# Four filler matmuls instead of nine ahead of the turned exponentials of a linear attention, none behind them

**Profiler page.** The page is one execution under the profiler, slowest core; times in us unless marked ns, Lnnn a source line. Parts: engine busy times, 40 slices in busy tenths (PEclk is TensorE's granted clock), DMA queues, the critical chain, the costliest instruction groups (busy, mean ns, idle before and its releaser), DMA issues.

```text
span 121.8 us, 2827 instructions; the slowest of 8 cores (120.2 to 121.8 us)
## 1 busy us (share of the span) xinstructions
PE 112.0 (92%) x1064; PEld 100.1 (82%) x1065; DVE 71.0 (58%) x256; ACT 63.0 (52%) x184; POOL 27.4 (22%) x54
## 2 busy tenths in 40 slices
PE   6999997999999999996999999977789998999992
PEld 6988895999987798895799956666779987899991
DVE  2268276525577688444479984977864765332141
ACT  4025803684437899890067266742800443485650
POOL 5167907192003000200770006201001003000000
PEclk9999999999999999959999999999999999999999
DMA  2779999999999997200000000000000000000000
GB/s 46 182 165 322 205 281 355 372 320 308 346 392 320 308 338 292 89 5 0 0 5 0 3 0 3 5 0 0 0 5 0 0 0 0 0 5 3 0 0 24
DMA packets 4048, 14.31 MB, mean 117 GB/s; under 512 B 577, under 2 KB 1730, under 8 KB 3394
## 3 DMA queue, kind: packets, MB, share of 16 engines
q1 hardware_dynamic: 4034, 14.13, 36.6%
HBM read 14.06 MB, written 0.07 MB: 116 GB/s over the span
## 4 chain that ended last, share of the span: by engine, by line
PE 76%; DVE 15%; issue 4%; ACT 1%; another core or an unknown queue 1%; POOL 1%; POOLq 1%; DVEq 0%; ACTq 0%
PE bank L1548 15%; PE bank L1567 12%; PE bank L1460 11%; PE bank L1338 5%; PE bank L1325 5%; PE bank L1474 4%; PE bank L1301 3%; PE bank L1292 2%; DVE rinv L878 2%; DVE negmb L869 2%; PE bank L1391 1%; PE bank L1256 1%; PE bank L1442 1%; DVE bn L763 1%; PE bank L1261 1%
## 5 line engine op out<-in xcount | busy, mean ns | idle before, releaser
L1460 PE MATMUL bank<-ones 128*128 128x128 f32 x148 | 23.5, 307 | 1.1 <-POOL ones L405 1.1
L1460 PEld LDWEIGHTS bank<-ones 128*128 128x128 f32 x148 | 21.6, 222 | 1.1 <-POOL ones L405 1.1
L1548 PE MATMUL bank<-xnT,moe 128*128 128x128 f32 x160 | 21.8, 278 | 0.3 <-DVE xnT L790 0.3
L1548 PEld LDWEIGHTS bank<-xnT,moe 128*128 128x128 f32 x160 | 19.5, 192 | 0.7 <-DVE xnT L790 0.7
L663 ACT ACTIVATE hs<-bank,moe 128x128 f32<-128x128 f32 x48 | 13.9, 368 | 8.3 <-PE bank L1548 8.3
L1567 PE MATMUL bank<-moe,hs 128*128 128x128 f32 x120 | 16.6, 278 | 0.0
L1567 PEld LDWEIGHTS bank<-moe,hs 128*128 128x128 f32 x120 | 14.8, 192 | 0.4
L399 POOL TENSOR_TENSOR rstd<-veps,neghalf 128x1 f32<-128x1 f32 x7 | 3.9, 558 | 39.6 <-DVE veps L776 33.8
L1021 DVE SCALAR_TENSOR_TENSOR acc<-bank,wgt,acc 128x128 f32<-128x128 f32 x16 | 5.6, 348 | 10.3 <-PE bank L1567 10.1
L514 ACT ACTIVATE early<-bank 128x384 f32<-128x384 f32 (+2 forms) x10 | 4.7, 479 | 5.9 <-PE bank L1717 1.7
L1474 PE MATMUL bank<-early 128*128 128x128 f32 x48 | 6.6, 281 | 0.0
(11 more groups left out here) (328 smaller groups left out, 218.3 us busy)
## 6 DMA issues: line engine op xcount, KB each, us to landing
moe<-moe_in SPq DMA_DIRECT2D x4, 1028.0 KB, 15.6
moe<-moe_in SPq DMA_DIRECT2D x4, 768.0 KB, 17.3
moe<-moe_in SPq DMA_DIRECT2D x4, 514.0 KB, 11.6
params<-params_in SPq DMA_DIRECT2D x1, 1100.0 KB, 12.1
params<-params_in SPq DMA_DIRECT2D x1, 802.0 KB, 6.9
params<-params_in SPq DMA_DIRECT2D x1, 768.0 KB, 10.5
params<-params_in SPq DMA_DIRECT2D x1, 455.0 KB, 4.1
early<-gens_in SPq DMA_DIRECT2D x1, 384.0 KB, 4.2
```

Of the source, the lines that this page charges most:

```text
L1460: mm(bank[ps][:, 0:128], ones[:], ones[:], start=True, stop=True)
L1548: last = mm(dst, expert(m, e)[:, cols], xnT[:, n], start=True, stop=True)
```

**Timings so far.**

- time, median of 3 runs: 123.7 us (123.68 to 137.59)
- the profiled execution's own time: 123.53 us
- span of its slowest core (core 4): 121.8 us
- spans of cores 0 to 7: 120.2, 121.1, 121.2, 121.1, 121.8, 120.6, 121.6, 121.5 us
- granted TensorE clock of cores 0 to 7: 1.0, 0.986, 0.985, 0.986, 0.986, 1.0, 0.986, 0.986
- TensorE busy with matmuls: 112.0 us (92% of the span)
- all fillers (L1460), 148 passes: 23.5 us; 11% of the chain that ended last
- VectorE, ScalarE, GpSimd busy: 71.0, 63.0, 27.4 us

**Computes.**

```python
def _L3_xattn_ref(x, context, Wq, Wkv, null_kv, ln_q_g, ln_q_b, ln_out_g, ln_out_b, Wout):
    q = x @ Wq
    kv = context @ Wkv
    k, v = jnp.split(kv, 2, axis=-1)
    q = layer_norm(q, ln_q_g, ln_q_b)
    ...                                   # 8 heads of 64; a null key and value in front
    q = jax.nn.softmax(q, axis=-1) * SCALE
    k = jax.nn.softmax(k, axis=2)
    ctx = jnp.einsum('bhnd,bhne->bhde', k, v)
    out = jnp.einsum('bhnd,bhde->bhne', q, ctx)
    out = out.transpose(0, 2, 1, 3).reshape(b, n, h * d)
    out = layer_norm(out, ln_out_g, ln_out_b)
    return out @ Wout
...
x = x + _L2_ffn_ref(_layernorm(x, axis=-1), ...)
x = x + _L3_xattn_ref(_layernorm(x, axis=-1), ctx_1024, ...)
x = x + _L3_ffn_ref(_layernorm(x, axis=-1), ...)
```

**Modification.** The fillers ahead of the four turns of the exponentials go from nine to four, and the one filler between the turns and the product with the context is left out. Everything else is as before.

```diff
                 last.then_inc(lno_ps, 1)
-                keep_clock(9)
+                keep_clock(4)
                 for j in range(BLOCKS):
                     cols = slice(128 * j, 128 * (j + 1))
                     pe.wait_ge(qe_ready, j // 2 + 1)
                     turned = nc.tensor.transpose(bank[QET_BANKS[j // 2]][:, cols], qe[:, cols], ident)
                     if j % 2:
                         turned.then_inc(qeT_ps, 1)
-                keep_clock(1)
                 pe.wait_ge(bd_ready, 2)
                 for j in range(BLOCKS):
                     pe.wait_ge(qeT_ready, j // 2 + 1)
                     last = mm(bank[O3_BANKS[j // 2]][:, 128 * j:128 * (j + 1)], qeT[:, j], Bd[:, j], start=True, stop=True)
```

**Effect.** About level: a run takes 0.48% less time than it did.

| | before | after |
|---|---|---|
| time, median of 6 runs each | 123.69 us | 122.88 us (122.73 to 123.11) |
| ratio to before | | 0.9952, 95% interval 0.9930 to 0.9975 |
| the profiled execution's own time | 123.53 us | 122.89 us |
| span of its slowest core | 121.8 us (core 4) | 121.2 us (core 3) |
| all fillers (L1460) | 148 passes, 23.5 us | 136 passes, 22.0 us |

The kernel is faster by 0.5%, between 0.25 and 0.7%. Three disturbed executions are in no ratio: one of the kernel before (137.59 us) and, in the experiments, one with only the filler behind left out (123.48) and one without fillers (135.52).

A forecast was written before the change was run, and what follows sets the result against it. The prediction took a serial hand-over between engines, with TensorE in line, as the bound, not arithmetic. Fewer fillers would bring the division from 98.40 to near 97.6 us: 123.7 - 0.8 = 122.9 us, between 122.4 and 123.8.

The forecast's parts named there:

- The price of a filler: In TensorE's program ahead of the turns, each filler costs 0.22 us; four would end at about 95.54 us.
- The first turn: On TensorE, the first two turns wait for the first half of the exponentials and start near 95.9 us, before 96.66.
- The copies and the product: ScalarE copies at about 96.3 and 96.7 us after its second exponential; context product near 96.8, division near 97.6.
- The total: Whole kernel: 123.7 - 0.8 = 122.9 us, expected between 122.4 and 123.8; within 2% given 0.94.
- A smaller gain by queueing: Turns of the second half and ScalarE's copies might queue behind each other; kernel then 123.2 us, no chance stated.
- The filler behind the turns: The one filler before the context product, 0.39 us, ran while ScalarE copied; taking it out adds almost nothing.
- Everything behind moves up: Behind the changed stage, the rest is a chain that simply moves up, keeping the 0.8 us gain.
- The clock: TensorE's clock might fall behind the turns, from gaps of some 0.9 us in 3; 124.3 us, one chance in ten.

**Why the prediction was right, and which of its terms was too large.**

**The main cause.** Nine filler matmuls of 0.22 us each stood ahead of the four turns of the exponentials in TensorE's program and held the first turn for 0.71 us past the moment at which the first half of the exponentials would have released it. With four, the turns start on the exponentials. The stage from the residual of the layer before to the first division fell from 8.76 to 8.10 us on every core, 0.66 us, and the kernel went from 123.69 to 122.88 us, a ratio of 0.9952 (0.9930 to 0.9975). With the fillers ahead cut to four and the one behind kept, the stage also took 8.10 us; with only the one behind left out, it took 8.76. So all of it comes from the fillers ahead.

**The price of a filler: right.** The forecast took 0.22 us each from the trace of the kernel before, and said that four would end at 95.54 us, ahead of the exponentials. Fourteen fillers showed 0.224 us each and made the stage 1.12 us longer, five times that. With no filler at all the stage took 8.10 us, as with four, so the price begins where the argument supposed: only what outlasts the first exponential counts.

**The first turn: right.** Forecast near 95.9 us, measured 95.93, 0.71 us sooner after the start of the exponentials (0.47 for 1.18).

**The copies and the product: mis-sized.** The forecast had ScalarE's copies start at about 96.3 us, held by its second exponential, the product near 96.8, and the division 0.8 us sooner than before. They started at 96.40 and 96.93 us, and the division came 0.66 us sooner. Two hand-overs make the difference. TensorE started the first turn 0.47 us after the exponentials began, where the forecast had the first half ready after half of their 0.75 us; so the turns gained 0.71 us, a little less than forecast. And what held the first copy was not the second exponential, which ended at 95.46 + 0.76 = 96.22 us, but the first two turns: they took 0.45 us from their start to ScalarE's release, and ScalarE sat idle for 0.19 us for them. From the start of the turns to that of the copies it is 0.47 us now and was 0.42 before. So the 0.71 us became 0.66 at the copies, the product and the division.

**The total: right, in part by luck.** 122.9 us was forecast and 122.88 measured, but 0.66 us is the part that the stage explains: 123.69 - 0.66 = 123.03 us, or a ratio of 0.9947, inside the measured interval. The further 0.15 us in the medians is not shown by any row of the stage, and it fills what the forecast had too much.

**A smaller gain by queueing: not what happened.** 123.2 us was to come if the second half of the turns and the copies queued behind each other. The gain of the stage fell short of 0.8 us, but not for that: the product waited for the first copy alone, and from the start of the copies to that of the product it is 0.53 us in the kernel before and in the changed one.

**The filler behind the turns: right.** It was to be worth almost nothing, since it ran while ScalarE copied. With only this filler left out the stage stayed at 8.76 us and the time at 0.9985 of before (0.9966 to 1.0003). The chain of waits of the kernel before had charged it with 0.22 us.

**Everything behind moves up: right.** From the first division to the end of the stage it took 3.07 to 3.08 us on every core of the kernel before, of the changed one and of the four with other fillers, and the granted clock was 1.00 on all of them from 93 to 117 us. From the end of the stage to the end of the span it took 20.3 to 20.4 us in the kernel before and in the changed one, so nothing was given back.

**The clock: the danger did not come.** One chance in ten was given to a fall of TensorE's clock behind the new gaps, and 124.3 us. In the changed kernel TensorE was busy for 1.54 of 2 us there and kept 1.00; its new idle time is 0.24 us ahead of the turns and 0.22 ahead of the product, 0.46 in all, where the forecast had gaps of some 0.9. Even with no fillers at all, and 1.13 us of idle time, it kept 1.00 and the kernel took 122.87 us. The price of 1.4 us for a fall was taken from cores that were said to end 1 to 1.6 us behind the two that had kept their clock near 52 us; their spans, 121.1 to 121.8 against 120.2 and 120.6 us, give 0.5 to 1.6. The Trainium skill, page "TensorE: Matmul & The Clock Gate", Part 1, says that "the default state is throttled, and activity releases the throttle". In these traces idle gaps of up to 1.13 us at this place left it released. What length of gap at this place would bring a fall was not tried.

**What to carry to other kernels.**

A filler in an in-order program is free only until the operand of the next real instruction is there; past that, each costs its full length, and the row to look at is the next instruction's idle time: if it has none and fillers stand in front of it, count how long before it its operand was ready. Do not take a filler's share of the chain of waits as its price, for a second path of the same length may stand behind it, as with the 0.22 us of the filler behind the turns here. When an engine is released sooner, follow the gain through each next hand-over: 0.71 us at the turns became 0.66 us at the copies.

**What the runs showed of the hardware that was not expected.**

TensorE's clock fell near 52 us, before the change acts, on some of the cores, six of eight in the kernel before and two in the changed one, and hardly any idle time stood ahead of the fall. On core 4 of the kernel before, TensorE was shown as busy for 5.96 of the 6 us from 44 to 50, at a clock of 1.00. The next two windows (length, PE, PEld, DVE, ACT, POOL, granted clock, DMA share, GB/s) are these, and in the one behind them, from 52 to 53 us, it was busy for all of the time at 0.50:

```profile
50.00:51.00 1.00, 1.00 (x9) 0.97 (x9) 0.18 (x1) 0.99 (x2) 0.00 (x0) 1.00 0.18 74
51.00:52.00 1.00, 1.00 (x8) 1.00 (x7) 0.67 (x2) 0.97 (x4) 0.00 (x0) 0.59 0.00 0
```

A core on which the clock fell shows a mean of 0.986 over its span, and which cores these are goes with which core is the slowest. In each of the six runs of the changed kernel the slowest core was one with a mean of 0.986; the median span of such cores was 120.8 us, and that of the others 119.8. In the runs of the four kernels with other fillers, and of the kernel before beside them, the cores at the lower clock had a median span of 121.4 us in the kernel before, 120.7 with the fillers ahead cut to four, 121.4 with the filler behind left out, 120.85 without fillers and 122.5 with fourteen. Read so, like with like, the steps are -0.7, 0.0, -0.55 and +1.1 us, and agree with those of the stage (-0.66, 0, -0.66, +1.12) to about 0.1 us, which the times of the slowest core alone did not quite (122.61 us with the fillers ahead cut to four, 0.92 under the kernel before). The medians of the cores that kept their clock do not follow so well: 120.05, 119.9, 120.0, 119.3 and 121.2 us in the same order. Their spans lie apart, in the kernel before mostly at 119.4 to 120.0 and at 120.6 to 120.7 us. The shortest span of each kernel does follow: 119.4, 118.8, 119.4, 118.8 and 120.4 us. Why the clock falls on some cores and not on others was not tried.
